# Last tile of a fused attention and expert block: the context moved inside the base product, v's copies shared between ScalarE and VectorE, base and low-rank products taken half by half

**Trace summary.** One profiled execution on the slowest core, in us unless ns is written; L12 is line 12 of the kernel. 1 busy time (PEld: TensorE's weight loads), 2 busy tenths in 40 slices (PEclk: granted clock), 3 DMA queues, 4 the chain that ended last, 5 costly groups with the idle time before them and its releaser, 6 DMA issues.

```text
span 1304.2 us, 30629 instructions
## 1 busy us (share of the span) xinstructions
PE 1249.7 (96%) x12324; PEld 645.2 (49%) x12324; DVE 1064.7 (82%) x1482; ACT 752.3 (58%) x1162; POOL 419.0 (32%) x336
## 2 busy tenths in 40 slices
PE   6897599999999999999999999999999999999998
PEld 4553244545545455555455555554555555555454
DVE  5787678888888888888888888888888888888884
ACT  4874655556666555566665555666655556665531
POOL 0112033323333443233333432333334323423320
PEclk9998799999999999999999999999999999999999
DMA  9824144443334444433344444433344444333230
GB/s 363 283 66 98 49 98 114 97 97 92 97 84 99 111 113 97 97 93 96 85 99 109 113 97 97 95 97 85 97 108 113 97 97 96 97 86 81 76 82 33
DMA packets 295444, 136.36 MB, mean 105 GB/s; under 512 B 265072, under 2 KB 266096, under 8 KB 295408
## 3 DMA queue, kind: packets, MB, share of 16 engines
q1 hardware_dynamic: 226464, 111.49, 32.7%
q10 hardware_dynamic: 68944, 24.39, 7.9%
HBM read 86.03 MB, written 33.03 MB: 91 GB/s over the span
## 4 chain that ended last, share of the span: by engine, by line
PE 83%; DVE 6%; DMA 4%; issue 2%; ACT 2%; SPq 1%; POOL 1%; DVEq 0%; ACTq 0%; POOLq 0%
PE acc L1499 23%; PE acc L1508 22%; PE dense_acc L1658 22%; PE attn_ps L1601 7%; PE dense_acc L1668 2%; DMA work<-wT_dram 2%; DMA turn_dram<-x_turned 1%; PE low_ps L1637 1%; PE low_ps L1630 1%; PE low_ps L1631 1%; PE dense_acc L1673 1%; ACT work L394 1%; PE dense_acc L1681 1%; DVE w_lo_k L983 1%; DVE work L1081 1%
## 5 line engine op out<-in xcount | busy, mean ns | idle before, releaser
L1658 PE MATMUL dense_acc<-base_parts,x 128*128 128x512 f16 x1488 | 330.9, 380 | 0.0
L394 ACT COPY work<-work 32x512 f16<-32x512 f16 x512 | 315.1, 615 | 13.7 <-PE attn_ps L1601 0.6
L1658 PEld LDWEIGHTS dense_acc<-base_parts,x 128*128 128x128 f16 x1488 | 146.1, 100 | 164.7 <-issue 1.8
L604 POOL TENSOR_TENSOR work<-work 128x1024 f16<-128x1024 f32 x32 | 68.7, 2147 | 229.5 <-ACT work L851 229.5
L571 POOL TENSOR_TENSOR columns<-columns 128x1 f32<-128x1 f32 x31 | 7.8, 251 | 412.6 <-ACT work L762 412.6
L1120 DVE SCALAR_TENSOR_TENSOR work<-acc,acc_to_a,biases_sb 128x512 f32<-128x512 f32 x192 | 136.3, 738 | 2.4 <-PE acc L1508 0.6
L1499 PE MATMUL acc<-w_hi_q,x_hi 128*128 128x512 f16 x496 | 118.9, 383 | 8.9 <-DVE work L1120 8.9
L725 ACT CAST x_hi<-x_turned 128x1024 f16<-128x1024 f32 x31 | 32.4, 1044 | 156.6 <-PE acc L1508 156.6
L1499 PE MATMUL acc<-w_hi_k,x_hi 128*128 128x512 f16 x496 | 118.8, 383 | 0.0
L1508 PE MATMUL acc<-w_hi_q,x_lo 128*128 128x512 f16 x496 | 118.5, 382 | 0.0
L1499 PE MATMUL acc<-v_parts,x_hi 128*128 128x512 f16 x496 | 117.5, 380 | 0.0
(11 more groups left out here) (209 smaller groups left out, 2063.6 us busy)
## 6 DMA issues: line engine op xcount, KB each, us to landing
work<-x_dram SPq DMA_DIRECT2D x64, 512.0 KB, 3.7
work<-work SPq DMA_DIRECT2D x256, 64.0 KB, 2.0
work<-x_dram SPq DMA_DIRECT2D x124, 128.0 KB, 3.8
x_turned<-turn_dram ACTq DMA_DIRECT2D x31, 512.0 KB, 3.2
out_dram<-work SPq DMA_DIRECT2D x31, 512.0 KB, 2.6
work<-wT_dram SPq DMA_DIRECT2D x16, 512.0 KB, 9.5
turn_dram<-x_turned SPq DMA_DIRECT2D x62, 128.0 KB, 4.0
turn_dram<-x_turned ACTq DMA_DIRECT2D x62, 128.0 KB, 4.4
```

The lines of the kernel that those rows point to most:

```text
L394: copy(diag[c * QD:(c + 1) * QD, :, c, j::NQ, :], src).then_inc(vdiag_ready, 1)
L604: nc.gpsimd.tensor_tensor(v_parts_t[:, :, 1, :], turned3, v_parts_t[:, :, 0, :], ALU.subtract).then_inc(v_lo_ready, 1)
L1658: nc.tensor.matmul(dense_acc[n][:, :], rows_part[:, k, :], w_part[:, k, cols], start=(k == 0 and m == 0), stop=False)
```

**Timings so far.**

| | before |
|---|---|
| time, median of 3 runs | 1306.97 us (1305.63 to 1308.54) |
| time of the profiled execution | 1306.03 us |
| its span | 1304.2 us |
| mean granted TensorE clock | 0.988 of full speed |
| PE busy | 1249.7 us (96%) |
| DVE busy | 1064.7 us (82%) |
| ACT busy | 752.3 us (58%) |
| POOL busy | 419.0 us (32%) |

**Task.**

```python
def block(x):                                  # x: (2, 2048, 1024)
    h = layernorm(x)
    q, k, v = ((h @ w.T + b).reshape(B, S, 32, 32) for w, b in (q, k, v))
    scores = einsum('bshd,bstd->bsht', q, k) / sqrt(32)
    x = x + einsum('bsht,bstd->bshd', softmax(scores), v).reshape(B, S, 1024)
    h = layernorm(x)
    weights, selected = top_k(h @ gate_w.T, 2)
    w_full = sum(one_hot(selected, 8) * softmax(weights)[..., None], axis=2)
    low = einsum('bsd,erd->ebsr', h, lora_A)
    return x + h @ base_w.T + base_b + 2.0 * einsum('ebsr,eor,bse->bso', low, lora_B, w_full)
```

**Modification.** VectorE takes 6 of the 16 copies of the last tile (all of group 3, half of group 2), four of them ahead of the sum of the exponentials. TensorE runs the last context after 33 of the 48 matmuls of the base product of the tile in front, the other 15 and 8 fillers behind it (16 fillers stood in the tail before). The gate of the tile in front moves behind the softmax on VectorE, and its low-rank low part into the tail. In the tail the second half of the base product starts before the low-rank product of the first half, and each half ends by itself.

```diff
-        def spread_v(copy, c):
+        def spread_v(copy, c, quads=range(NQ)):
-            for j in range(NQ):
+            for j in quads:
...
 ScalarE
+            def last_step(t):
+                x2_high(t - 1)
+                act.wait_ge(v_lo_ready, t + 1)
+                act.wait_ge(scored, t + 1)
+                spread_v(nc.scalar.copy, 0, range(NQ - 1))
+                exponentials(t)
+                spread_v(nc.scalar.copy, 0, range(NQ - 1, NQ))
+                spread_v(nc.scalar.copy, 1)
+                spread_v(nc.scalar.copy, 2, range(NQ // 2))
+                probabilities_high(t)
+                gate_exp(t - 1)
+                low_copy(t - 1)
...
 VectorE
             def last_step(t):
-                gate_top(t - 1)
+                dve.wait_ge(v_lo_ready, t + 1)
+                spread_v(nc.vector.tensor_copy, 3)
                 sum_exponentials(t)
                 probabilities(t)
+                gate_top(t - 1)
+                spread_v(nc.vector.tensor_copy, 2, range(NQ // 2, NQ))
+                probabilities_low(t)
                 gate_rest(t - 1)
-                probabilities_low(t)
-                low_low(t - 1)
 
             def tail(t):
                 turn_context(t - 1)
                 attention_end(t - 1)
                 stats2(t - 1)
+                low_low(t - 2)
                 norm2(t - 1)
...
 TensorE
+            def lora_half(p, n):
+                pe.wait_ge(low_hi_ready, p + 1)
+                pe.wait_ge(lowt_ready, p + 2)
+                cols = slice(n * HALF, (n + 1) * HALF)
+                for low_part, up_part in ((0, 0), (0, 1), (1, 0)):
+                    mm = nc.tensor.matmul(dense_acc[n][:, :], low_parts[:, low_part, :], lora_parts[:, up_part, cols],
+                                          start=False, stop=(low_part == 1))
+                mm.then_inc(base_acc, 1)
...
                 if not tile(t, 1):
                     experts(t - 1)
-                    dense_all(t - 1)
+                    pe.wait_ge(base_free, 2 * t - 1)
+                    dense(0, 0, KC)
+                    pe.wait_ge(base_free, 2 * t)
+                    dense(1, 0, 3)
                     context(t)
+                    dense(1, 3, 5)
+                    turn_low(t - 1)
+                    dense(1, 5, KC)
+                    pe.wait_ge(b_biased, 2 * t + 2)
+                    keep_busy(KC)
                     dense_lora(t - 1)
                     return
...
             def tail(t):
-                pe.wait_ge(b_biased, 2 * t)
-                keep_busy(2 * KC)
                 turn2(t - 1)
                 keep_busy(KC // 2)
                 pe.wait_ge(x2hi_ready, t)
-                for n in range(NB):
-                    pe.wait_ge(base_free, 2 * t - 1 + n)
-                    dense_terms(n, 0, 2, True)
+                pe.wait_ge(base_free, 2 * t - 1)
+                dense_terms(0, 0, 2, True)
                 experts(t - 1)
-                for n in range(NB):
-                    dense_terms(n, 2, 3, False)
+                dense_terms(0, 2, 3, False)
+                pe.wait_ge(base_free, 2 * t)
+                dense_terms(1, 0, 1, True)
                 turn_low(t - 1)
-                dense_lora(t - 1)
+                dense_terms(1, 1, 2, False)
+                lora_half(t - 1, 0)
+                dense_terms(1, 2, 3, False)
+                lora_half(t - 1, 1)
```

More of the change, by code:

```diff
@@ L868, in spread @@
                     spread_v(nc.scalar.copy, c)
+            def last_step(t):
[10 more added lines that the diff above has]
+                low_copy(t - 1)
             def step(t):
+                if not tile(t, 1):
+                    return last_step(t)
                 one = isinstance(t, int) and t == 1
@@ L874, in step @@
                 exponentials(t)
-                if not tile(t, 1):
-                    gate_exp(t - 1)
                 if one:
@@ L885, in step @@
                     high_parts("base", w_hi["base"], 6, 7)
-                if not tile(t, 1):
-                    low_copy(t - 1)
-                    return
                 k_high(t + 1)
```

**Outcome.** Run time stayed within half a per cent, down by 0.16%.

| | before | after |
|---|---|---|
| time, median of 20 runs each | 1306.47 us (1305.21 to 1309.0) | 1303.80 us (1302.79 to 1308.94) |
| ratio after / before | | 0.9984, 95% interval 0.9977 to 0.9991 |
| profiled execution: time / span | 1306.03 / 1304.2 us | 1305.29 / 1303.5 us |
| PE / DVE / ACT / POOL busy | 1249.7 / 1064.7 / 752.3 / 419.0 us | 1248.9 / 1071.3 / 748.0 / 417.7 us |
| mean granted TensorE clock | 0.988 | 0.988 |

The kernel is faster, by about 2.1 us by the ratio (1.2 to 3.0). The two profiles reach the last step 1.58 us apart, although the instructions up to there are the same. So from here on every time of the last step is counted from one mark that all kernels share: the start of VectorE's row maximum of the last tile (1262.17 us before, 1263.75 us after).

What follows compares the result with a forecast made beforehand. The prediction took one chain through the last two steps as the bound, with TensorE's base product ahead of the last context. Context 2.0 us plus last product 1.0 us gave 3.0 us, 1306.97 to 1304.0 us, range 1302.2 to 1305.8.

Steps and rivals of the forecast that it cites:

- TensorE's order bounds the context before, its operands after: Last step: TensorE's 39 and 9 base matmuls delay the context to 1276.1 us; with 15 moved behind, its operands decide.
- GpSimd's bias add could hold VectorE's copies: Last step: the 2.36 us bias add, starting at 1265.08 us, could hold the copies to 1267.5, the low part to 1274.7.
- The context gains about 2.0 us: Last context starts earlier by 1.4 to 3.25 us, less about 0.3 us for the gate: about 2.0 us.
- uncontended: VectorE's four copies before the sum of exponentials at up to 0.5 us each; low part near 1273.5 to 1274 us.
- contended case: GpSimd's bias add holds VectorE's copies to 1267.5 us, and so the low part of the probabilities to 1274.7 us.
- The upper end: With 15 matmuls behind it, TensorE could start the last context 3.25 us earlier, at 1272.85 us.
- The rest of the gate, now in front of the transpose, costs 0.3 us: VectorE, last step: the rest of the gate ahead of the context's transpose takes about 0.3 us off the context's gain.
- The last products gain 1.0 us: Tail: low-rank halves cover ScalarE's copy (0.4 us idle TensorE), one of two last VectorE finishes stays exposed: 1.0 us.
- The sum is 3.0 us, the time 1304.0 us: Whole kernel: the context's 2.0 us and the last product's 1.0 us, from 1306.97 to 1304.0 us.
- The likeliest class: Whole kernel: faster by over 0.2%, chance 0.58, against 0.38 for within 0.2% and 0.04 for slower.
- the way to the other side: Last 48 matmuls twice as long at the lower clock, half the filler gone: +10 us, 1314 us; called unlikely, no own chance.

**Why the time came out near the forecast, and which term of it was off.**

The change made the kernel faster by 2.1 us (ratio 0.9984, interval 0.9977 to 0.9991; medians 1306.47 and 1303.80 us). The forecast time, 1304.0 us, was 3.0 us less than a first median of 1306.97 us: the time came out 0.2 us from it, but part of that closeness is luck. The median before came out 0.5 us lower over 20 runs, which made up for much of a gain that was smaller than forecast, 2.1 us (1.2 to 3.0) by the ratio. The main cause is that the last context no longer stands behind the whole base product of the tile in front: its transpose starts 1.23 us earlier, counted from the last tile's row maximum, and the last base and low-rank products with their finishes are 1.04 us shorter. With the context alone put back behind all 48 matmuls of that product, the transpose came 1.18 us later and the gain was gone (ratio 1.0005, 0.9996 to 1.0014); with the order of the last products alone put back, the stretch from the last base product to the finishes was 13.78 us again instead of 13.40, and both finishes stood behind it (ratio 0.9997, 0.9989 to 1.0006). In both of these profiles part of the loss, 2.5 us and 1.2 us, was a fall of TensorE's clock to its lower level.

Point by point:

- **TensorE's order bounds the context before, its operands after.** Held: the context was released by TensorE's own matmuls before; after, TensorE waits 2.14 us for VectorE's low part of the probabilities. But the reading that this low part, there at 1274.15 us, was the last operand before was wrong. The context also waits for the 16 copies of v, and ScalarE's last four of them ended at 1275.44 us, only 0.66 us ahead of the context. So the new place among the matmuls needs the shared copies to be worth all of its gain: with all copies on ScalarE the context started 0.83 us earlier than in the kernel before, with the sharing 1.22 us.
- **GpSimd's bias add could hold VectorE's copies.** Held, and it is what kept the gain small. The third of VectorE's four 32x512 copies took 2.33 us instead of 0.29 and ended 0.14 us after GpSimd's bias add. With the bias add held back until VectorE had finished the gate, beside a transpose out of PSUM, the four copies took 1.44 us instead of 3.37, the transpose of the context came 1.92 us earlier, the end of the last finish 1.26 us, and the ratio to the kernel before was 0.9971 (0.9961 to 0.9982). The Trainium skill, "SBUF — State Buffer", section "Who interferes with whom", states that VectorE and GpSimd share a pair of SBUF ports (VectorE has another pair of its own) as an exclusive lock, taken by VectorE's copies in their 2-port modes and, against a GpSimd instruction that reads SBUF, by its instructions with two SBUF inputs. The runs agree: the copy was held, and so was, once the bias add started behind the sum of the exponentials, the scaling of the probabilities (two SBUF inputs, 3.08 us instead of 1.22), while VectorE's sum of exponentials, a reduction, took its usual 1.22 us beside the bias add in the kernel before. No row names the mode in which a copy ran.
- **The context gains about 2.0 us.** This is the step that failed in size: 1.23 us. It was a middle between an uncontended and a contended case (1.4 to 3.25 us, less 0.3 us). The upper end was TensorE's bound alone; the low part as the forecast put it without contention (1273.5 to 1274 us) allowed 2.1 to 2.6 us. With the bias add held back behind the gate it was done at 1272.81 us on the clock of the profile before, in part because four copies took 1.44 us where up to 2 us had been allowed, and the context started 3.15 us earlier than before the change. The contended case came true: its low part was put at 1274.7 us on the clock of the profile before, and was done at 1276.32 us, which is 1274.74 us on that clock. The trace before had already put the bias add just where the copies fall, so a mean over both cases was not called for.
- **The rest of the gate, now in front of the transpose, costs 0.3 us.** It cost nothing that shows: the transpose began 0.02 us after the context.
- **The last products gain 1.0 us.** Held: 0.38 us of TensorE and 0.66 us of VectorE.
- **The sum is 3.0 us, the time 1304.0 us.** The terms add to 2.29 us in the profiles, 0.7 us less, all of it in the context. The median of 1303.80 us lies in the range all the same. The likeliest class, faster by over 0.2%, was not reached by the ratio of 0.9984, though the interval reaches past it (0.9977).
- **The clock might fall over the last 48 matmuls because half of the filler is gone (the way to the other side).** Not in the profile of the changed kernel, where those ran at 1.00. The 15 matmuls moved behind the context seem to do the filler's work: with the context behind all 48, so that they were gone from there, TensorE had 1.48 us of work in 4 us and the clock was 0.52 in the next 6 us. That cost 2.5 us, not the 10 us of the forecast: of the last 48 matmuls only the first 16 were slowed (4.87 us instead of 3.63), and from then on the clock was 0.99 to 1.00. The forecast looked for the danger only there. The new wait ahead of the context can cost it too: two of four profiles with a wait of 1.95 to 2.48 us lost 1.2 us on the context.

Sharing the copies by itself was worth little as placed. With the context put back behind the 48 matmuls and the copies still shared, the context started 0.05 us earlier than in the kernel before. With all 16 back on ScalarE it started 0.39 us later than in the kernel after, and the ratio to the kernel before was 0.9989 (0.9981 to 0.9998), again with 1.2 us lost to the clock in its profile.

**What to carry to other kernels.**

Before saying which operand a step waits for, read the end of each one that it waits for; here the copies of another engine came 1.29 us behind the operand that was named. When work is moved to VectorE, look at what GpSimd runs at that time: if the moved instructions copy within SBUF or read two SBUF tiles, add most of the length of GpSimd's instruction once (2.05 and 1.86 us of 2.4 us here). Moving GpSimd's instruction off one victim only helps if it lands beside something that it does not hold, here a reduction (1.22 us in both cases) or a transpose out of PSUM (1.97 us against 1.95); check what it meets there before moving it. And a matmul block taken out from in front of a late operand leaves TensorE a wait: look at the clock there in more than one profile, and keep enough work behind it. Whether filler in that wait pays, the runs here left open.

**What the runs showed of the hardware.**

- A train of four short VectorE copies (0.28 us each) did not keep GpSimd out: GpSimd's bias add, 0.5 us behind the first, got in after the second copy, and the third copy waited for all of it (2.33 us). In the three other profiles in which the bias add met the four copies they took 3.42 to 3.65 us together, against 1.40 and 1.44 us where it did not.
- A copy of 32x512 f16 took VectorE 0.29 us and ScalarE 0.62 us.
- After nearly the same wait of TensorE the granted clock was 1.00 in two profiles (waits of 2.14 and 1.95 us) and 0.50 in two others (2.14 and 2.48 us): for these waits the fall could not be read off the kernel, only from the profile of each execution.
